# One setup placed inside a load stage, a final pass over eight graphs in place, and shorter reciprocal roots

**Trace summary.** How to read it: one execution, slowest core, us unless ns; L and a number is a source line. 1 busy time by engine, 2 the same in 40 slices (tenths; PEclk the granted TensorE clock), 3 DMA queues, 4 the chain that set the end, 5 groups by cost and what they waited for, 6 DMA issues and landing times. The chain is left out here.

```text
span 2517.3 us, 64968 instructions
## 1 busy us (share of the span) xinstructions
PE 2217.7 (88%) x26935; PEld 1773.9 (70%) x26935; DVE 1893.8 (75%) x4276; ACT 1452.5 (58%) x2842; POOL 470.3 (19%) x472
## 2 busy tenths in 40 slices
PE   4898888888887699999999999989989999999978
PEld 2576666666566487787787687787787788778758
DVE  5788787787785586886886886887788688588454
ACT  2876876786785372582483474375277267258214
POOL 1564564564560000100000000000000000010010
PEclk9898898898888799999899899999899899999986
DMA  5776776776666200620530350260170171061025
GB/s 148 222 228 181 234 217 190 221 229 192 211 196 224 100 2 26 209 70 18 161 126 1 122 182 2 89 215 1 40 255 10 35 235 35 18 208 54 1 79 142
DMA packets 210071, 323.03 MB, mean 128 GB/s; under 512 B 63346, under 2 KB 137202, under 8 KB 209778
## 3 DMA queue, kind: packets, MB, share of 16 engines
q1 hardware_dynamic: 209778, 318.88, 40.4%
HBM read 301.99 MB, written 16.84 MB: 127 GB/s over the span
## 5 line engine op out<-in xcount | busy, mean ns | idle before, releaser
L570 PE MATMUL acc<-vec,mat 128*128 128x130 f16 x4096 | 439.1, 225 | 30.6 <-DVE vec L1414 23.3
L572 PE MATMUL acc<-vec,mat 128*128 128x65 f16 x4096 | 425.7, 196 | 0.0
L570 PEld LDWEIGHTS acc<-vec,mat 128*128 128x128 f16 x4096 | 380.9, 100 | 35.4 <-DVE vec L1414 24.7
L572 PEld LDWEIGHTS acc<-vec,mat 128*128 128x128 f16 x4096 | 372.4, 100 | 5.9
L638 PE MATMUL acc<-cat,scr 128*128 128x130 f16 x2048 | 354.8, 220 | 15.6 <-DVE scr L1341 15.6
L638 PE MATMUL acc<-vec,scr 128*128 128x130 f16 x2048 | 354.3, 220 | 0.0
L638 PE MATMUL acc<-vec_d,cols 128*128 128x130 f16 x2048 | 354.1, 220 | 0.0
L879 ACT ACTIVATE scr<-cols,s2st 128x512 bf16<-128x512 f32 x512 | 328.1, 714 | 5.7 <-PE acc L638 4.2
L838 ACT ACTIVATE mat<-tp 128x512 f16<-128x512 f32 x365 | 216.2, 597 | 161.3 <-PE tp L554 160.4
L1235 DVE SCALAR_TENSOR_TENSOR mat<-tp,mat 128x512 f16<-128x512 f32 x365 | 248.2, 688 | 65.3 <-ACT mat L838 47.7
L1028 POOL TENSOR_TENSOR mat<-scr,mat 128x512 f16<-128x512 f32 (+3 forms) x214 | 239.5, 1122 | 247.9 <-ACT mat L800 247.6
(11 more groups left out here) (251 smaller groups left out, 4836.7 us busy)
## 6 DMA issues: line engine op xcount, KB each, us to landing
rows<-in_adj_dram SPq DMA_DIRECT2D x384, 512.0 KB, 4.9
cols<-in_adj_dram SPq DMA_DIRECT2D x96, 512.0 KB, 5.8
cols<-in_adj_dram SPq DMA_DIRECT2D x32, 384.0 KB, 5.5
rows<-in_adj_dram SPq DMA_DIRECT2D x32, 256.0 KB, 2.8
x_scratch<-xt SPq DMA_DIRECT2D x16, 512.0 KB, 3.4
v_scratch<-yred SPq DMA_DIRECT2D x8, 520.0 KB, 2.9
mat<-v_scratch SPq DMA_DIRECT2D x8, 520.0 KB, 5.8
cat<-in_x_dram SPq DMA_DIRECT2D x8, 512.0 KB, 4.4
```

The lines of the kernel that those rows point to most:

```text
L570: pe.matmul(a[:, o:o + 2 * D], mat[:, j, i, 0, :], vec[:, j, :], start=(j == 0), stop=False, skip_group_check=True)
L572: ins = pe.matmul(a[:, o:o + D], mat[:, j, i, 1, :], vec[:, j, 0:D], start=False, stop=(j == NB - 1), skip_group_check=True)
```

**Timings so far.**

| | us |
|---|---|
| median of 3 runs | 2528.66 (2522.89 to 2530.54) |
| the profiled execution | 2519.09 |
| its span | 2517.3 |
| PE busy | 2217.7 (88%) |
| DVE busy | 1893.8 (75%) |
| ACT busy | 1452.5 (58%) |
| POOL busy | 470.3 (19%) |
| mean granted PE clock, as a share of full speed | 0.915 |

**Computes.**

```python
h = maximum(layernorm(x), 0); x = x + L0(h, adj)   # K = (adj+adjT)/2 * sigmoid(U UT), degree-normalised, K @ h
h = maximum(layernorm(x), 0); x = x + L1(h, adj)   # graph attention, one head: masked softmax, @ Wh, elu
h = maximum(layernorm(x), 0); x = x + L2(h, adj)   # two-layer messages, adj @ m, a GRU cell
h = maximum(layernorm(x), 0); x = x + L3(h, adj)   # batch norm over ALL graphs, (I - D^.5 A D^-.5) @ (Hn W + b), leaky relu
```

**Patch.** Three things are put together. (1) `prepare` and `setup` of graph 0, with their parts on PE and ACT, are issued at fixed chunk numbers of graph 0's 64-chunk loop instead of behind it. `prepare` reads `x` of graph 0 from a DMA of its own into `h_sq`; the last graph's layer-0 product goes to another PSUM bank (`y_last`), and graph 0's `s1` products use two banks in turn. (2) The final pass holds all eight graphs in `mat` at once, and 32 chunks run without a break. The loads of the first seven graphs are issued before the last graph's `v` is stored. One matmul of 512 columns that nobody reads (`stay_warm`) follows each chunk. The leaky relu is added into `x` in place. (3) `rsqrt` is one scaled Newton step and one step of higher order, nine linked instructions.

```diff
-WARM = (64, 16, 8, 12, 9, 3)
-FIN = 4
+WARM = (64, 16, 8, 12, 9, 3, 1)
-RSQRT_STEPS = 11
+RSQRT_STEPS = 9
...
-    ch.link(eng.tensor_scalar(yi, t.bitcast(I32), -1.0, 1597463007.0, ALU.mult, ALU.add))
-    for _ in range(3):
-        ch.link(eng.scalar_tensor_tensor(out=t, in0=y, scalar=-0.5, in1=y, op0=ALU.mult, op1=ALU.mult))
-        ch.link(eng.tensor_tensor(t, t, x, ALU.mult))
-        ch.link(eng.scalar_tensor_tensor(out=y, in0=t, scalar=1.5, in1=y, op0=ALU.add, op1=ALU.mult))
+    ch.link(eng.tensor_scalar(yi, t.bitcast(I32), -1.0, 1595932665.0, ALU.mult, ALU.add))
+    ch.link(eng.scalar_tensor_tensor(out=t, in0=y, scalar=-0.703952253, in1=y, op0=ALU.mult, op1=ALU.mult))
+    ch.link(eng.tensor_tensor(t, t, x, ALU.mult))
+    ch.link(eng.scalar_tensor_tensor(out=y, in0=t, scalar=0.703952253 * 2.38924456, in1=y, op0=ALU.add, op1=ALU.mult))
+    ch.link(eng.scalar_tensor_tensor(out=t, in0=y, scalar=0.6123724357, in1=y, op0=ALU.mult, op1=ALU.mult))
+    ch.link(eng.tensor_tensor(t, t, x, ALU.mult))
+    ch.link(eng.scalar_tensor_tensor(out=t, in0=t, scalar=-2.0412414523, in1=t, op0=ALU.add, op1=ALU.mult))
+    ch.link(eng.scalar_tensor_tensor(out=y, in0=t, scalar=1.875, in1=y, op0=ALU.add, op1=ALU.mult))
...
+                if i == 0:
+                    sp.wait_ge(slog_done, B * NCH)
+                    sp.dma_start(h_sq, xs[0]).then_inc(xf_in, 16)
...
+            for t in range(B - 1):
+                load_final(t)
             store_v(B - 1)
-            sp.wait_ge(x3_out, B * 16)
             sp.wait_ge(v3_out, B * 16 + 16)
...
+            load_final(B - 1)
+            for t in range(B):
+                sp.wait_ge(f_add, (t + 1) * NQ)
+                sp.dma_start(outv[t], fin_x[t]).then_inc(fin_out[t], 16)
...
             y_block(B - 1, 0)
-            for n in range(NB):
-                for k in range(NQ):
-                    a_chunk(0, NQ * n + k, False)
-                    if n + 1 < NB:
-                        y_block(B - 1, n + 1, k)
+            for c in range(TCH):
+                a_chunk(0, c, False)
+                if c // NQ + 1 < NB:
+                    y_block(B - 1, c // NQ + 1, c % NQ)
+                if c == 20:
+                    pe.wait_ge(sig_done, B * NCH)
+                    h_transposed(0, 1)
+                if c == 26:
+                    wh_product(0)
+                if c == 27:
+                    s12_products(0)
+                if 28 <= c < 32:
+                    s1_product(0, c - 28)
+                if c == 36:
+                    max_transposed(0)
+                if c == 40:
+                    max_spread(0)
...
-            for t in range(0, B // FIN):
-                final_transposed(t, 0)
-                for c in range(FIN * NQ):
...
-                pe.wait_ge(f_y, t * (FIN * NQ) + FIN * NQ)
+            final_transposed(0)
+            for c in range(B * NQ):
...
+                ins.then_inc(f_out, 1)
+                stay_warm(acc[0][:, 1, :], WARM[6])
...
-            for half in range(2):
-                h_parts(0, 1, half)
-            h_copy(0, 1)
-            s1_copies(0)
-            for part in range(3):
-                setup(0, part)
+            for c in range(TCH):
+                a_hi(0, c, False)
+                if c == 16:
+                    for half in range(2):
+                        h_parts(0, 1, half)
+                if c == 22:
+                    h_copy(0, 1)
+                if 29 <= c < 33:
+                    s1_copy(0, c - 29)
+                if c == 44:
+                    setup(0, 0)
+                if c == 48:
+                    setup(0, 1)
+                if c == 52:
+                    setup(0, 2)
...
+            for c in range(TCH):
+                if c % (NQ * CB) == NQ * (CB - 1):
+                    y_post(B - 1, c // (NQ * CB))
+                a_lo(0, c, False)
+                if c == 4:
+                    dve.wait_ge(xf_in, 16)
+                if c in (4, 7, 10, 12, 18):
+                    prepare(0, (4, 7, 10, 12, 18).index(c), prep, h_sq)
+                if c in (33, 38, 42, 46, 50, 51, 55):
+                    setup(0, (33, 38, 42, 46, 50, 51, 55).index(c), ch)
...
+                dve.scalar_tensor_tensor(out=xq, in0=acc[c % 2][:, 0, 0:CB * C].rearrange("p (i c) -> p i c", c=C),
+                                         scalar=0.01, in1=xq, op0=ALU.mult, op1=ALU.add).then_inc(f_y, 1)
+                dve.wait_ge(f_y, c + 1)
+                dve.tensor_tensor(xq, xq, fin_r[c % 2].rearrange("p (i c) -> p i c", c=C), ALU.add).then_inc(f_add, 1)
```

More of the change, by code:

```diff
@@ L209, in gnn_kernel @@
         fmat = mat[:, :, :, :, :].rearrange("p j i s c -> p (j i s c)").bitcast(F32)
-        fin_v = [fmat[:, t * NB * D:(t + 1) * NB * D].rearrange("p (i c) -> p i c", c=D) for t in range(FIN)]
-        fin_x = [fmat[:, FIN * NB * D + t * NB * C:FIN * NB * D + (t + 1) * NB * C]
-                 .rearrange("p (i c) -> p i c", c=C) for t in range(FIN)]
+        fin_v = [fmat[:, t * NB * D:(t + 1) * NB * D].rearrange("p (i c) -> p i c", c=D) for t in range(B)]
+        fin_x = [fmat[:, B * NB * D + t * NB * C:B * NB * D + (t + 1) * NB * C]
+                 .rearrange("p (i c) -> p i c", c=C) for t in range(B)]
         fin_vt = [scr[:, 0:512], scr[:, 512:1024]]
         fin_r = [scr[:, 1024:1280], scr[:, 1280:1536]]
-        fin_y = [scr[:, 1536:1792], scr[:, 1792:2048]]
         t_elu = scr[:, 2816:2816 + CB * C].rearrange("p (i c) -> p i c", c=C)
@@ L231, in gnn_kernel, with s1_ps @@
         mx_ps = acc[0][:, 2, 128:257]
-        s1_ps = [tp[:, 0, :], tp[:, 1, :], acc[1][:, 2, :], tp[:, 0, :]]
+        y_last = acc[1][:, 0, :]
+        def s1_ps(b, c):
+            if b == 0:
+                return acc[1][:, 1 + c % 2, :]
+            return (tp[:, 0, :], tp[:, 1, :], acc[1][:, 2, :], tp[:, 0, :])[c]
         hT_ps = [[acc[0][:, i, :].bitcast(F16) for i in range(2)], [acc[i][:, 2, :].bitcast(F16) for i in range(2)]]
@@ L245, in gnn_kernel @@
         xn_in, x3_out, v3_out = sem("xn_in"), sem("x3_out"), sem("v3_out")
+        xf_in = sem("xf_in")
         w3_in, e_set = sem("w3_in"), sem("e_set")
-        fin_in = [sem(f"fin_in{i}") for i in range(FIN)]
-        fin_out = [sem(f"fin_out{i}") for i in range(FIN)]
+        fin_in = [sem(f"fin_in{i}") for i in range(B)]
+        fin_out = [sem(f"fin_out{i}") for i in range(B)]
         at_done, slog_done, sig_done, asum_done, kf_done, khi_done, klo_done, kup_t = (
@@ L294, in gnn_kernel @@
         SET_POOL, SET_IDENT, SET_WAT, SET_WA, SET_DVE = 9, 1, 16, 27, 29
-        DEG_STEPS, V_STEPS = 3 + RSQRT_STEPS, 107
+        DEG_STEPS, V_STEPS = 3 + RSQRT_STEPS, 101
         SETUP_STEPS = 8
-        F_SUMS, F_FOLD, F_ALL = 1, 21, 22
+        F_SUMS, F_FOLD, F_ALL = 1, 19, 20
         @block.sync
@@ L405, in _, with load_final @@
             sp.dma_start(b3row, L3b.rearrange("(o c) -> o c", o=1)).then_inc(w3_in, 16)
+            def load_final(t):
+                sp.dma_start(fin_v[t], vs[t]).then_inc(fin_in[t], 16)
+                sp.dma_start(fin_x[t], xs[t]).then_inc(fin_in[t], 16)
+            sp.wait_ge(l3_done, B * (NB // 2))
+            sp.wait_ge(v3_out, (B - 1) * 16 + 16)
+            sp.wait_ge(x3_out, B * 16)
+            for t in range(B - 1):
+                load_final(t)
             store_v(B - 1)
-            sp.wait_ge(x3_out, B * 16)
             sp.wait_ge(v3_out, B * 16 + 16)
[L411 to L431, removed]
+            load_final(B - 1)
+            for t in range(B):
+                sp.wait_ge(f_add, (t + 1) * NQ)
+                sp.dma_start(outv[t], fin_x[t]).then_inc(fin_out[t], 16)
+            for t in range(B):
+                sp.wait_ge(fin_out[t], 16)
         USES = NB // 2
@@ L510, in y_block @@
                 o = (i % CB) * P
+                bank = y_last if b == B - 1 else y_ps
                 for j in range(NB) if part is None else range(CB * part, CB * part + CB):
@@ L513, in y_block @@
                         pe.wait_ge(v0_done, b * 2 + 2)
-                    pe.matmul(y_ps[:, o:o + P], mat[:, j, i, 0, :], vec[:, j, 0:2 * C],
+                    pe.matmul(bank[:, o:o + P], mat[:, j, i, 0, :], vec[:, j, 0:2 * C],
                               start=(j == 0), stop=False, skip_group_check=True)
-                    ins = pe.matmul(y_ps[:, o:o + C], mat[:, j, i, 1, :], vec[:, j, 0:C],
+                    ins = pe.matmul(bank[:, o:o + C], mat[:, j, i, 1, :], vec[:, j, 0:C],
                                     start=False, stop=(j == NB - 1), skip_group_check=True)
@@ L556, in a_chunk @@
                 ins.then_inc(a2t_done, 1)
-            y_block(B - 1, 0)
-            for n in range(NB):
-                for k in range(NQ):
-                    a_chunk(0, NQ * n + k, False)
-                    if n + 1 < NB:
-                        y_block(B - 1, n + 1, k)
             def vec_part(a, o, i, js):
@@ L595, in wh_product, with s12_products @@
```

(91 more changed lines are left out.)

**Forecast.** The prediction took each of three places to be bound by a chain, not by an engine's total. Setup 18, final pass 13 and roots 6.5 summed to about 38 us less, so 2491 us, range 2474 to 2508.

**After the run.** The kernel now needs 1.6% less time.

| | before | changed |
|---|---|---|
| median, us | 2525.77 (4 runs) | 2486.49 (2485.56 to 2490.21, 4 runs) |
| the profiled execution's span, us | 2517.3 | 2485.5 |

The ratio is 0.9844 with a 95% interval of 0.9821 to 0.9868: 39 us less (33 to 45). The two profiled executions differ by 31.8 us only; that of before is one of the shorter ones.

The account below looks back on a forecast made before the run.

Parts of the forecast that it names:

- Setup in the load stage: Graph 0's load stage: 38 us of setup running by itself go away, 20 us return as stalls, net 18 us less.
- the 20 us: Graph 0's 64-chunk loop: estimated stalls from setup inserts, hidden only up to the slack of the two-bank ring.
- Final pass: Final 32 chunks: without the pause, with one more matmul each, clock stays up; 51 us instead of 62.7, 12 to 14 less.
- its 0.2 us: Final pass: cost of one more matmul per chunk at full clock, estimated from 390 columns in 0.39 us.
- the way to a slower end that was named: Extra matmul doesn't hold the clock, final pass 72 us; no setup hides, inserts cost 38 us; 2533 us; slower 0.02.
- Roots: Layers 2 and 3: each root loses 0.4 us, two per graph on the chain, 8 times 0.8, 6.5 us less.

**Why the prediction was right.**

The kernel went from 2525.8 to 2486.5 us, 39 us less; 38 us had been forecast, as a sum of three terms. The main cause is no single part: the setup of graph 0 inside its load stage alone gave 18 us (14 to 23), the new final pass alone 12 us (9 to 16), the shorter roots alone 6.6 us (4 to 9), each from the ratio of its times to those of the kernel before (medians 2507.6, 2514.6 and 2519.2 us against 2526.8). Their sum, 37 us, is the whole within the interval of the change (33 to 45): they act in stages that follow one another. The total was right for a sound reason, that each part has a chain of its own; inside each of the three terms something was off, and in part it cancelled.

*Setup in the load stage, forecast 18 us.* The step was: 38 us of lone setup go, 20 come back as stalls in the 64 chunks. In the traces the lone stretch went from 40.6 us to 1.8, 39 us; the chunk loop grew from 81.0 us (758.5 to 839.5) to 108.2 (750.4 to 858.6), so 27 came back, not 20. Against that, graph 0's layer 1 starts at full clock and with its first masks at hand: from its first matmul on it takes 68.5 us instead of 72.0, which the forecast had left out. From the end of layer 0 to the end of graph 0's layer 1 it was 193.7 us before, 178.6 in the changed kernel and 177.0 with this part alone: 15 to 17 us by the traces, 18 (14 to 23) by the times. So the mechanism was right, the 20 us were too few, and the 18 came near because 3.5 us of layer 1 made up for half of that. What came back shows in two ways. Waits in the loop of the kernel before (who waited for whom: us in total, times, longest):

```profile
DVE mat L1235 <- ACT mat L838: 24.9, 51, 3.8
...
PE tp L554 <- DVE mat L1235: 6.0, 22, 0.7
```

and of the changed kernel:

```profile
DVE mat L1256 <- ACT mat L853: 36.0, 36, 5.3
PE tp L559 <- DVE mat L1256: 14.9, 22, 2.8
```

DVE waits longer for ACT's high parts, and PE for DVE, where a piece of `prepare` or `setup` stands between two parts of a chunk. And while PE does the projections of graph 0 it has next to no slack, at less than full clock; a window over that part of the loop (columns: us, busy PE, PEld, DVE, ACT and POOL, granted clock, DMA share, GB/s):

```profile
798.00:822.00 24.00, 22.69 (x186) 17.49 (x187) 7.82 (x12) 7.89 (x15) 1.34 (x2) 0.72 0.34 112
```

PE is busy for 22.7 of 24 us at a mean clock of 0.72, DVE for 7.8. Windows over the whole loop, before and after:

```profile
758.50:839.50 81.00, 63.49 (x778) 55.23 (x776) 51.60 (x87) 42.21 (x74) 5.78 (x9) 0.93 0.65 211
```

```profile
750.40:858.60 108.20, 82.07 (x869) 69.97 (x867) 67.22 (x134) 51.08 (x90) 6.11 (x9) 0.82 0.52 163
```

PE's busy time grew by 18.6 us, and the granted clock of the loop went from 0.93 to 0.82. How the 27 us divide between the setup's own work, the waits and the clock was not measured.

*Final pass, forecast 13 us.* It gave 12, but half of the reason given was wrong. The step was that without the pause between the halves, and with one more matmul per chunk, the clock stays up. Without those matmuls the clock stays at 1.00 through all 32 chunks, and from the last graph's layer 3 to the end it takes 87.3 and 87.6 us in two profiles, against 94.1 with them (the kernels' times, 2482.0 and 2486.5 us, have intervals that overlap). What counts is the pause: the pass no longer stops between graph 3 and graph 4. With that one wait of PE for DVE put back (and no extra matmuls) the kernel took 2505.6 us, the second 16 chunks 41.4 us at clock 0.53. The size came out right because the extra matmuls were charged at about what they cost; there was some luck in it, since the forecast halved a row of 390 columns to get its 0.2 us, and for 512 columns the same row gives 0.25 (an estimate). The chain of work of the changed kernel shows the chunk: transposes (L781), products (L793), the extra matmul (L468):

```profile
2453.59 0.44 PE tp L781 x4
2454.03 0.84 PE acc L793 x8
2454.87 0.22 PE acc L468
2455.09 0.44 PE tp L781 x4
```

A chunk takes 1.50 us, 0.44 + 0.84 + 0.22, where it took 1.28 at full clock before. The Trainium skill, "TensorE: Matmul & The Clock Gate", section "Wait — 56ns, not 53.3ns?", gives 215.7 ns from start to start for matmuls of 512 columns at full clock; the 0.22 us here agree. Since the clock held without these matmuls, the way to a slower end that was named, the extra matmul failing to hold the clock, was no way as long as the pause was gone; whether they would hold it over a pause is open.

*Roots, forecast 6.5 us.* They gave 6.6 in the times, but for the most part in another stage, so the size was luck. The step was that in layers 2 and 3 two roots per graph lie on the chain, 0.8 us a graph, and layer 0 wasn't counted. In the traces layer 0 lost about 7 us, 0.9 us a graph: 756.8 us in the mean of three kernels with the old roots, 749.8 in the mean of five with the new. Layer 2 of a graph took 59.2, 59.2 and 59.6 us in the mean with the old roots and 58.7 to 59.1 in the five kernels with the new, 0.4 us less, as forecast for one root. Layer 3 lost nothing that shows (69.7 to 70.7 us with the old, 70.4 to 70.8 with the new). In the sum over seven graphs of layers 1 to 3 none of it can be seen (1398.7, 1406.9, 1410.0 us with the old roots; 1406.5 with the new ones alone, 1404.9 in the changed kernel), since it differs by more between executions.

In layer 0 the root of the degrees stands alone at each graph's end. Timeline of DVE before the change:

```profile
392.59 0.29 DVE L1208 TENSOR_REDUCE st<-bn_sum 128x16 f32<-128x128 f32 x1 [2.98 <-ACT mat L808]
...
395.56 0.68 DVE L1214 TENSOR_TENSOR tmp<-cat,st 128x512 f32<-128x512 f32 x1
```

and with the new roots alone:

```profile
389.64 0.29 DVE L1211 TENSOR_REDUCE st<-bn_sum 128x16 f32<-128x128 f32 x1 [2.99 <-ACT mat L811]
...
392.19 1.29 DVE L1217 TENSOR_TENSOR tmp<-cat,st 128x512 f32<-128x512 f32 x2
```

DVE has been idle for 3 us and the next product waits for these scales: 2.97 us from the sum to them before, 2.55 after, 0.42 us for two links. The other 0.5 us a graph comes from elsewhere. From one such sum to the next a graph of layer 0 has two lengths. With the old roots, in three kernels, 18 of 21 took 91.7 to 92.5 us and three 90.4 to 90.5; with the new, in five kernels, 21 of 35 took 91.2 to 91.9 us and 14 took 89.3 to 90.3. The long ones lost 0.3 us in the mean and the short ones 0.9, and the rest is that the short length came more often. In the kernels with the new roots the granted clock was 0.88 to 0.90 in the short graphs (0.86 in the one of 90.3 us) and 0.85 to 0.87 in the long ones. Why the short length is more frequent with the new roots stays open.

**What to carry to other kernels.**

Look at what PE does just before the granted clock falls, not only at how busy it is afterwards: a pause of a microsecond at the seam of two halves cost 20 us here, and with the seam gone the clock held without the filler matmuls, which cost 7 us. Work that is moved into another stage comes back there in part, 27 of 39 us in this case; price it by the slack of the chain that binds that stage. And a few linked instructions that stand alone between a wait and the next product are worth their full length, 0.42 us for two links here. A saving of that size in a stage that has two lengths has to be read at equal length and over several executions; one pair of profiles doesn't show it.

**What the runs showed of the hardware.**

In the final pass the clock fell to its lower level, and stayed there to the end, after very little: PE idle for 0.93 us, then 0.24 us, in the kernel before and again in the one with the wait put back. It did not come back although PE was then busy for 38.9 of 41.4 us with the same small float32 transposes and products. The Trainium skill, "TensorE: Matmul & The Clock Gate", section "A second HAM failure mode: psum-queue depth-cycling", says that frequent short idle gaps between groups of matmuls make the clock swing; here one seam was enough.

A stage of identical work has two or three lengths. Layer 1 of a graph took 70.4 to 70.8 us or 72.1 us in the changed kernel, and the 72.1 us cases are those that began at the lower clock. Windows of the changed kernel over the first 4 us of layer 1, of a graph with 70.4 us and of one with 72.1:

```profile
1058.40:1062.40 4.00, 3.86 (x40) 2.71 (x41) 4.00 (x10) 4.00 (x7) 0.36 (x1) 1.00 0.68 224
1256.90:1260.90 4.00, 3.86 (x11) 1.55 (x12) 3.92 (x9) 4.00 (x7) 0.21 (x1) 0.57 0.79 242
```

The clock column is the third from the right. Layers 1 to 3 of seven graphs took 1398.7 to 1410.0 us in different profiled executions, 11 us apart, which is more than the whole worth of the roots; layer 1 makes up 3.5 us of the 11 (496.9 and 500.4 us over the seven graphs), and what makes up the rest was not followed. The profiled execution of before had the shortest sum, and the two profiles alone show 7.5 us less gain than the medians.
